# Product 1 of the layers with 4096 inputs in one level, and another order of stores, loads and sums

**Trace summary.** How to read it: one execution, slowest core, us unless ns; L and a number is a source line. 1 busy time by engine, 2 the same in 40 slices (tenths; PEclk the granted TensorE clock), 3 DMA queues, 4 the chain that set the end, 5 groups by cost and what they waited for, 6 DMA issues and landing times.

```text
span 1803.1 us, 31745 instructions; the slowest of 8 cores (1786.2 to 1803.1 us)
## 1 busy us (share of the span) xinstructions
PE 1705.9 (95%) x10131; PEld 1006.0 (56%) x10248; DVE 1226.8 (68%) x1833; ACT 362.5 (20%) x743; POOL 129.7 (7%) x176
## 2 busy tenths in 40 slices
PE   5899999999999998998999998999999989879898
PEld 3466666666666445655665445666665446534565
DVE  6787777777777877666676766555556765456664
ACT  5122233333444100000000011222221001100111
POOL 0000000000000000000000000000000111101111
PEclk9999999999999999999999999999999999989999
DMA  9444455555473647766779456666669688976885
GB/s 295 139 132 162 163 165 164 164 164 164 141 232 142 202 156 224 233 199 211 228 242 307 161 150 201 226 220 220 219 216 314 140 168 234 256 200 140 214 208 111
DMA packets 91455, 352.91 MB, mean 196 GB/s; under 512 B 10528, under 2 KB 10528, under 8 KB 88096
## 3 DMA queue, kind: packets, MB, share of 16 engines
q1 hardware_dynamic: 66240, 250.64, 44.4%
q0 software_dynamic: 24512, 91.76, 18.8%
q10 hardware_dynamic: 544, 8.48, 1.4%
HBM read 273.24 MB, written 85.98 MB: 199 GB/s over the span
## 4 chain that ended last, share of the span: by engine, by line
PE 84%; DMA 9%; DVE 3%; issue 2%; DVEq 0%; SPq 0%; ACT 0%; ACTq 0%
PE ps L717 56%; PE ps L755 27%; DMA sW<-TS 4%; DMA TS<-sW 2%; DMA sW<-W 2%; PE ps L689 2%; DMA sF<-X 1%; DVE sST L934 0%; DVE sW L995 0%; DVE sW L1054 0%; DVE sW L1081 0%; DVE sW L1013 0%; DVE sF L1064 0%; PE ps L673 0%; DVE sM L1118 0%
## 5 line engine op out<-in xcount | busy, mean ns | idle before, releaser
L717 PE MATMUL ps<-sF,sW 128*128 128x512 bf16 (+1 forms) x5115 | 1177.8, 381 | 25.0 <-DVE sW L995 12.0
L717 PEld LDWEIGHTS ps<-sF,sW 128*128 128x128 f16 x5232 | 513.6, 98 | 576.5 <-issue 32.6
L755 PE MATMUL ps<-sF,sW 128*128 128x256 f16 (+1 forms) x3512 | 442.5, 275 | 30.2 <-DVE sW L995 25.3
L755 PEld LDWEIGHTS ps<-sF,sW 128*128 128x128 f16 x3512 | 346.0, 99 | 128.3 <-issue 34.6
L755 PE MATMUL ps<-sW 128*128 128x256 bf16 x1248 | 163.5, 277 | 16.1 <-DMA sW<-TS 16.0
L755 PEld LDWEIGHTS ps<-sW 128*128 128x128 f16 x1248 | 123.7, 99 | 49.2 <-issue 18.9
L980 DVE TENSOR_TENSOR sW<-sW 128x1024 f16<-128x1024 f16 x230 | 149.2, 682 | 0.1
L1054 DVE TENSOR_TENSOR sW<-sW 128x1024 f16<-128x1024 f16 x208 | 136.7, 686 | 7.5 <-DVE sW L995 0.5
L1000 DVE TENSOR_TENSOR sW<-sW 128x2048 f16<-128x2048 f16 x48 | 58.8, 1224 | 115.5 <-PE ps L717 115.5
L1559 ACT ACTIVATE ps<-ps 128x256 f32<-128x256 f32 x118 | 43.4, 368 | 400.3 <-PE ps L755 353.0
L1113 DVE TENSOR_TENSOR sM<-ps,sM 128x512 f32<-128x512 f32 x94 | 64.4, 685 | 61.0 <-ACT sM L1582 46.0
(11 more groups left out here) (65 smaller groups left out, 824.0 us busy)
## 6 DMA issues: line engine op xcount, KB each, us to landing
sW<-W SPq DMA_DIRECT2D x128, 512.0 KB, 5.5
sW<-TS SPq DMA_DIRECT2D x120, 512.0 KB, 5.6
sW<-WC SPq DMA_DIRECT2D x64, 512.0 KB, 4.4
TS<-sW SPq DMA_DIRECT2D x36, 512.0 KB, 8.9
sW<-WX SPq DMA_DIRECT2D x32, 512.0 KB, 4.6
sW<-WZ SPq DMA_DIRECT2D x32, 512.0 KB, 4.6
sW<-WO SPq DMA_DIRECT2D x32, 512.0 KB, 8.5
OUT<-sM POOLq DMA_DIRECT2D x62, 256.0 KB, 6.4
```

Of the source, the lines that this page charges most:

```text
L717: mm = e.matmul(ps[bank][:], w[:, k * 128:(k + 1) * 128], x[:, k * TH:(k + 1) * TH], start=(m in (5, 2, 1) and k == 0), stop=(k == nk - 1) ...
L755: mm = e.matmul(ps[bank][:, lo:lo + 256], w[:, k * 128:(k + 1) * 128], x[:, k, :], start=(start and k == 0), stop=(k == n - 1), skip_group ...
```

**Old kernel.**

| what | value |
|---|---|
| time, median of 3 runs | 1811.15 us (1811.14 to 1813.67) |
| the profiled execution's own time | 1804.69 us |
| its span on the slowest core | 1803.1 us |
| busy: TensorE / VectorE / ScalarE / GpSimd | 95% / 68% / 20% / 7% of the span |
| weight loads of TensorE (beside the matmuls) | 56% of the span |
| DMA over the span | 352.91 MB, mean 196 GB/s |
| layer conv_w, 690 to 1072 us | TensorE busy 360.63 us, granted clock 0.98, DMA share 0.69 |
| layer W2, 1072 to 1450 us | TensorE busy 369.06 us, granted clock 0.99, DMA share 0.71 |
| layer W_out, 1450 to 1640 us | TensorE busy 164.00 us, granted clock 0.94, DMA share 0.85 |
| layer W3, 1640 to 1803 us | TensorE busy 149.49 us, granted clock 0.97, DMA share 0.72 |

**Computes.**

```python
def attn(h):                       # W_in [8192, 2048], conv_w [4096, 4096], W_out [2048, 4096]
    x, z = split(h @ W_in.T)       # 4096 columns each
    x = x @ conv_w.T
    return (x * D * silu(z)) @ W_out.T      # D [4096]; the delta branch has no effect on the output

def ffn(h):                        # W1 [4096, 2048], W2 [4096, 4096], W3 [2048, 4096]
    h = relu(h @ W1.T + b1)
    h = relu(h @ W2.T + b2)
    return h @ W3.T + b3

xn = layernorm(x)                  # x [1, 8192, 2048], float32
out = x + attn(xn) + ffn(xn)
```

**Change tried.** Product 1 of the four layers with 4096 inputs is no longer cut a second time (`DEEP`); its inner weight sums, token sums, stores and loads are left out. On SyncE the stores of new token sums, the weight loads and the token loads stand in another order, and one weight load waits for other events. The block loads of the next layer, issued by GpSimd for two of the layers and by SyncE for the last, are issued by ScalarE for all three. On VectorE the token sums of products 5 and 2 are made at other places, `sum_2(n0)` of a layer's first pair comes before two closings, and the inner token sums of the first layers (`x_inner_sums`) come earlier; TensorE waits there for single sums instead of all four.

```diff
-DEEP = (5, 2, 1)
+DEEP = (5, 2)
+IN_ORDER = {1: 1, 3: 2, 2: 3, 4: 4}
...
+SUM_USES = [(Q1, 5)]
+for _q in range(G16 // 2, QL + 1):
+    SUM_USES += [(_q, 1)] if nested(1, _q) else []
+    SUM_USES += [(_q + 1, 5), (_q + 1, 2)] if _q < QL and nested(5, _q + 1) else []
...
         def sync_program(e):
...
-                if q == BASE[6] // 2 - 1:
-                    load_last("21")
...
+                if xn and made(UNO[(N, 5, 2)]):
+                    store_sum(UNO[(N, 5, 2)])
+                    store_sum(UNO[(N, 5, 3)])
                 if N <= QL:
                     e.wait_ge(s_m[7], done(g0))
                     load_block(2 * N + 1, 3)
...
+                new = xn and made(UNO[(N, 5, 2)])
                 if M <= QL:
                     e.wait_ge(s_m[6], done(g1))
                     load_block(2 * M, 0)
-                new = xn and made(UNO[(N, 5, 2)])
                 if new:
-                    store_sum(UNO[(N, 5, 2)])
-                    store_sum(UNO[(N, 5, 3)])
                     store_sum(UNO[(N, 2, 2)])
                 if xn:
                     refill(UNO[(N, 5, 2)])
                 if M <= QL:
-                    e.wait_ge(s_m[7], done(g1))
+                    whole(e, 1, g1)
+                    e.wait_ge(s_w[6], done(g1))
+                    e.wait_ge(s_w[7], done(g1))
                     load_block(2 * M, 1)
-                    load_block(2 * M + 1, 0)
-                    load_block(2 * M + 1, 1)
                 if xn:
-                    refill(UNO[(N, 5, 3)])
                     if new:
                         store_sum(UNO[(N, 5, 4)])
+                    refill(UNO[(N, 5, 3)])
                     refill(UNO[(N, 2, 2)])
+                if M <= QL:
+                    load_block(2 * M + 1, 0)
+                if xn:
                     if new:
                         store_sum(UNO[(N, 2, 3)])
                     refill(UNO[(N, 5, 4)])
...
+                if M <= QL:
+                    e.wait_ge(s_m[7], done(g1))
+                    load_block(2 * M + 1, 1)
...
         def pool_program(e):
...
-                for s in (4, 5):
-                    if p == BASE[s] - 3:
-                        stored(BASE[s - 1] - 1)
-                        whole(e, 5, BASE[s] - 1)
-                        load_blk(s, "22")
...
         def tensor_program(e):
...
-                e.wait_ge(s_ws[m], 4 * nth(m, q) - (4 - i if q > Q1 else 0))
+                e.wait_ge(s_ws[m], 4 * nth(m, q) - 4 + (i if q > Q1 else IN_ORDER[i]))
...
-                    e.wait_ge(s_xt[m], x_count(m, q, i if q > Q1 else 4))
+                    e.wait_ge(s_xt[m], x_count(m, q, i if q > Q1 else IN_ORDER[i]))
...
         def vector_program(e):
...
             w_sum(3, 5)
             w_sum(3, 2)
+            e.wait_ge(s_norma, 4)
+            x_inner_sums(5)
+            x_inner_sums(2)
+            e.wait_ge(s_f[1], 4)
+            x_inner_sums(1)
             make_d(2)
...
                     close6(g1)
                     if N <= QL:
                         sum_5(n1)
+                        sum_2(n0)
                         form_3(s + 1)
                     close7(g0)
                     close7(g1)
                     if N <= QL:
-                        sum_2(n0)
                         sum_2(n1)
...
-                    if new:
-                        token_sum(N, 2, 1)
-                        token_sum(N, 2, 2)
                     sum_6(g1)
                     close7(g0)
                     make_e(g1)
-                    if new:
-                        token_sum(N, 5, 4)
                     sum_7(g1)
                     sum_2(n0)
+                    if new:
+                        token_sum(N, 2, 1)
                     close6(g1)
                     if xn:
                         inner_12(N, 5)
-                    if new:
-                        token_sum(N, 2, 3)
                     sum_2(n1)
                     if xn:
                         inner_sum(N, 2, 1)
                     close7(g1)
+                    if new:
+                        token_sum(N, 2, 2)
+                        token_sum(N, 5, 4)
                     if xn:
                         inner_sum(N, 2, 2)
                         inner_22(N, 5)
                         inner_sum(N, 2, 3)
                         inner_sum(N, 2, 4)
                     if new:
-                        token_sum(N, 2, 4)
+                        token_sum(N, 2, 3)
                     if xn:
                         inner_12(N, 2)
+                    if new:
+                        token_sum(N, 2, 4)
...
         def scalar_program(e):
...
+            def load_next(s, b):
+                o = BLK[b] * 8192
+                e.dma_start(block(s, b), dram[SRC[s]][:, o:o + 8192]).then_inc(s_next[b], 16)
...
+                if N in QFIRST:
+                    e.wait_ge(s_m[4], done(g1))
+                    load_next(s, "21")
...
+                    if before:
+                        load_next(s, "22")
...
+                if before:
+                    e.wait_ge(s_m[3], done(n1))
+                    load_next(s, "12")
+                    whole(e, 2, n1)
+                    load_next(s, "11")
```

More of the change, by code:

```diff
@@ L245, in build_program @@
         s_blk = {b: sem(f"blk{b}") for b in BLK}
-        s_last = {b: sem(f"last{b}") for b in BLK}
+        s_next = {b: sem(f"next{b}") for b in BLK}
         s_z = [sem(f"z{i}") for i in range(3)]
@@ L407, in whole, with landed @@
                 e.wait_ge(s_m[m], plain(m, g))
+        def landed(e, s, b):
+            if s == 3:
+                e.wait_ge(s_blk[b], 16)
+            else:
+                e.wait_ge(s_next[b], 16 * (s - 3))
         def sync_program(e):
@@ L450, in load_block @@
                 e.dma_start(blk(g, i), dram[WNAME[layer(g)]][:, c0:c0 + 2048]).then_inc(s_wr[WSLOT[(g, i)]], 16)
-            def load_last(b):
-                o = BLK[b] * 8192
-                e.dma_start(block(6, b), dram[SRC[6]][:, o:o + 8192]).then_inc(s_last[b], 16)
             def store_sum(n):
@@ L545, in sync_program @@
                     refill(UNO[(N, 2, 4)])
-                if q == BASE[6] // 2 - 2:
-                    whole(e, 2, BASE[6] - 1)
-                    load_last("11")
             for u, b in enumerate(("22", "11")):
@@ L705, in product @@
                     e.wait_ge(s_w[m], done(g))
[L706 to L709, removed]
+                if first and m in (5, 2) and s >= 3:
+                    landed(e, s, {5: "22", 2: "11"}[m])
                 for k in range(nk):
@@ L1039, in inner_sum @@
                 n = nth(m, q)
[L1040 to L1046, removed]
+                k, mm = SUM_USES[SUM_USES.index((q, m)) - 1]
                 e.wait_ge({1: s_ia, 2: s_ib, 3: s_ic, 4: s_ic}[i][mm], nth(mm, k))
@@ L1208, in blocks @@
                 for b in bs:
[L1209 to L1212, removed]
+                    landed(e, s, b)
             stats(0)
@@ L1277, in vector_program @@
             pieces(0, 7, 2)
-            e.wait_ge(s_norma, 4)
-            x_inner_sums(5)
             w_sum(4, 5)
@@ L1286, in vector_program @@
             w_sum(5, 2)
-            x_inner_sums(2)
             close7(2)
@@ L1296, in vector_program @@
             inner_12(2, 2)
-            e.wait_ge(s_f[1], 4)
-            x_inner_sums(1)
             w_inner_sums(2, 1)
@@ L1705, in scalar_program @@
                 xn = N <= QL and nested(5, N)
+                s = layer(g0) + 1
                 out_21(g0)
@@ L1722, in scalar_program @@
                 out_11(g1)
+                before = N + 1 in QFIRST
+                if before:
+                    for g in range(BASE[s - 1] - 3, BASE[s - 1]):
+                        e.wait_ge(s_st[g % 3], st_val(g))
                 if xn:
```

**After the run.** The kernel after takes 1750.16 us (median of 4 runs, 1748.72 to 1750.52); the kernel before took 1811.14 us in the same comparison (1809.58 to 1813.67). Executions in which one die ran at a lower clock are left out of all times and ratios here.

The account below looks back on a forecast made before the run. TensorE was taken to bound the layers with 4096 inputs, while also waiting there. Terms of +16 - 35 - 12 - 3 = -34 us gave 1777 us, range 1756 to 1802 us.

Parts of the forecast that it names:

- Added matmuls: Layers with 4096 inputs: product 1 as two plain products, 6.9 instead of 6.1 us, for 20 pairs adds 16 us.
- Waits given back: TensorE's waits from 690 us on, for late weight sums, token sums and first weight sums: 35 of some 53 us return.
- 25.3 us for the late weight sum: TensorE's wait in four places for a weight sum that VectorE makes late; most of it was expected to go.
- 16.0 us for token loads: TensorE's wait for token sums coming back from DRAM; most goes, as their loads now precede two of three weight loads.
- Its reason: VectorE's 25.3 us before buffers still being stored mostly go through six sums in four buffers, early stores and weight sums ahead.
- Layer ends: TensorE's 12.0 us for a layer's first weight sums hang on block and weight transfers and mostly stay.
- Slow clock: Matmuls run slow after such waits, 16 in 3.57 instead of 1.91 us; some 12 us come back.
- Start: At the kernel's start, inner token sums move into idle VectorE time; about 3 us come back.

**Why the prediction was right in direction and wrong in size.**

The main cause of the 61 us is a chain in two in-order programs. In the kernel before, VectorE made a token sum into a ring buffer whose previous content was still being stored, because SyncE's queue issued that store late; the weight sum that TensorE needs next stood behind that token sum. VectorE stood 25.3 us, TensorE 25.3 us in four places; of the 49 us of waits that the change took away, this is the largest part. With both orders put back and all else kept, the chain returned (22.1 us in four places) and the kernel took 0.9932 of the time before; with only the queue's order put back 0.975, with only VectorE's order put back 0.9689, with both new 0.9661. So the two orders carry 2.7 of the 3.4 percentage points, some 49 of the 61 us; of the 31 us of waits that came back with them on the slowest core the chain was 22.1, late token loads 7.1 and the weight sum of product 6 3.6 us, less 1.9 us of other waits that went. Each order alone breaks the chain: an early store frees the buffer, and a weight sum placed ahead no longer stands behind the wait.

*Added matmuls, +16 us: the size is borne out by the blocks' durations.* In the kernel after six plain products run back to back from 709.17 to 729.89 us, 3.45 us each, so a pair's product 1 takes 6.9 instead of 6.1 us, for 20 pairs. No run took the matmuls alone. One level alone in the kernel before gave 0.9981 (0.9942 to 1.002): the 16 us and what the missing loads gave back nearly cancel.

*Waits given back, forecast 35 of 53 us: this is the step that failed in size.* The forecast took back most of the 25.3 us for the late weight sum and of the 16.0 us for token loads, and almost nothing else. These two fell to 0 and 4.6 us: 36.7 us back, close to the 35. Too low were two others. The waits for the first weight sums of a layer, which the forecast let stand, fell from 12.0 to 5.7 us. And a fourth kind, 6.1 us in four places for the weight sum of product 6, stood in the trace but in no term of the sum; it went too, with 0.4 us for an inner sum new. All in all 59.4 us became 10.7 us, 49 us back, 14 more than forecast. The fourth kind has two causes: with one level alone in the old orders it was 3.6 us, so product 1's second level made part of it, and with VectorE's order alone put back in the kernel after it was 3.7 us, so the token sums that stand ahead of it in that order made the rest.

*Its reason was half right.* The prediction gave "six sums instead of nine in four buffers" first, and then the early stores and the weight sums placed ahead. With one level alone in the old orders VectorE still stood 28.4 us for stores: the number of sums was not the cause of that wait. It mattered for another: with the new orders and product 1 still in two levels, nine sums, TensorE waited 26.0 us for token loads on the slowest core, with six sums 4.6 us. So the level pays for its matmuls only beside the new orders, by the loads that it leaves out; the new orders with product 1 still in two levels took 1776.81 and 1785.36 us, against 1750.16 us; no interval stands behind that difference.

*Layer ends, forecast "mostly stays": wrong in size.* The forecast hung these 12.0 us on block and weight transfers. VectorE's timeline bears the weight transfers out, before and after (the last change of layer, with the matmuls that waited):

```profile
1606.55 1.22 DVE L995 TENSOR_TENSOR sW<-sW 128x2048 f16<-128x2048 f16 x1 [12.17 <-DMA sW<-W]
1607.92 2.29 PE L717 MATMUL ps<-sF,sW 128*128 128x512 bf16 x5 [9.67 <-DVE sW L995]
```

```profile
1549.78 1.23 DVE L986 TENSOR_TENSOR sW<-sW 128x2048 f16<-128x2048 f16 x1 [9.83 <-DMA sW<-W]
...
1555.46 1.29 DVE L1145 TENSOR_TENSOR sM<-ps,sM 128x512 f32<-128x512 f32 x2
...
1556.54 5.30 PE L708 MATMUL ps<-sF,sW 128*128 128x512 bf16 x16 [4.85 <-DVE sM L1145]
```

The 4.8 us for a closing (VectorE's last addition to a block of an output tile, L1145) are the same wait under another name: the closing now stands behind the moved weight sum, and that one stood 9.83 us for its weights. Why 5.7 us are left and not 12.0 is not shown. With the block loads on GpSimd and SyncE again it was 5.7 us as well. Over the cores these waits were 7.3 to 12.5 us in the kernel before and 6.0 to 9.2 us with one level alone in it, and at most 6.9 us in every other kernel run here. All of those have the weight sum ahead of the closings, one has the full token loads, one the old issuers and one both old orders. That points to the moved sum, which was not undone alone.

*Slow clock, forecast 12 us, came out at about 19 us.* TensorE's busy time fell by 2.8 us with 16 us of matmuls added. After a wait of 5.75 us the kernel before ran 16 matmuls in 3.57 us where 1.91 us is usual, and the next 8 in 1.84 where 1.04 us is usual: 2.4 us for one wait at half the clock, 1.2 instead of 2.4 GHz. The granted clock was 0.50 from 706.1 to 711.2 us, over these 24 matmuls, and 1.00 from 711.2 to 716 us. "TensorE: Matmul & The Clock Gate" of the Trainium skill says in Part 1, "The HAM clock gate", that the throttled state is the default and activity releases it; these two stretches agree. As a second estimate, the missing share of the clock times the span is 31 us before (0.983 of 1803.1 us) and 9 us after (0.995 of 1748.4 us), 22 us less with the waits themselves counted in. The 12 us were meant for 35 us of waits; at the same rate 49 us of waits make 17 us, so most of this miss follows from that of the waits.

*Start, forecast 3 us: borne out in size.* Two waits of 4.7 us together for inner weight sums at 79 and 86 us are absent from the trace of the kernel after; other waits before 600 us grew, so that their sum fell by 2.8 us (25.5 to 22.7 us on the slowest cores). No run isolates this part.

*Sum.* +16 - 49 - 19 - 3 = -55 us, the 54.7 us by which the spans of the two profiled runs differ; as the 19 us come from the busy time with the 16 us put in, this shows that the terms together cover the difference, not that each is right. 6 us more lie between the profiled run of the kernel before and its median, and no trace explains them. Against the forecast's terms the miss is 14 us of waits (6 at the layer ends, 6 for the weight sum of product 6, 2 in the two kinds that were priced) and 7 us of slow clock that went with them.

**What to carry to other kernels.**

When an engine waits for a sum, look at what the maker of the sum stood for one instruction earlier in its own program: here the weight sum was innocent and the instruction ahead of it waited for a store. Such a chain can be cut at either end, by issuing the store earlier or by placing the needed work ahead of the one that waits; undoing one cut alone will then not bring the wait back, so undo both before calling a part worthless. More arithmetic on the bounding engine can pay where it takes away loads that come back late; in this kernel it did so only after the larger wait was gone. And give every line of the waits view a term in the sum: the one left out here cost 6 us of the miss.

**What the runs showed of the hardware that was not expected.**

The slow matmuls after waits: some 49 us of waits went and some 19 us of matmul time with them, 0.4 us for each us of waiting on average. In the run with the new orders and product 1 in two levels, the blocks after three waits of different length (timeline of TensorE):

```profile
988.86 1.86 PE L746 MATMUL ps<-sW 128*128 128x256 bf16 x8 [8.16 <-DMA sW<-TS]
...
1365.95 1.87 PE L746 MATMUL ps<-sW 128*128 128x256 bf16 x8 [2.99 <-DMA sW<-TS]
...
1568.88 1.86 PE L746 MATMUL ps<-sW 128*128 128x256 bf16 x8 [11.05 <-DMA sW<-TS]
```

And in the kernel after:

```profile
901.90 1.03 PE L746 MATMUL ps<-sW 128*128 128x256 bf16 x8 [1.32 <-DMA sW<-TS]
```

The block took 1.86 to 1.87 us after 2.99, 8.16 and 11.05 us of waiting, and 1.03 us, as without a wait, after 1.32 us. The slow clock does not end with that block. From the block's start on, the granted clock was 0.67 over 4.5 us behind the wait of 2.99 us, 0.65 over 6.6 us behind 8.16 us and 0.63 over 6.6 us behind 11.05 us, and 1.00 in the stretches after that. The missing share times the stretch gives an estimate of the time lost: 1.5, 2.3 and 2.4 us. The loss grew far less than the wait, so by these rows three waits of 3 us cost more beyond their own length than one of 9 us.

The first block alone can also mislead. In the kernel before, after a wait of 2.29 us, it ran at nearly its usual 1.04 us, and the 16 plain matmuls behind it took 5.27 us, where 3.62 us is usual:

```profile
771.78 1.11 PE L755 MATMUL ps<-sW 128*128 128x256 bf16 x8 [2.29 <-DMA sW<-TS]
772.68 5.27 PE L717 MATMUL ps<-sF,sW 128*128 128x512 bf16 x16
```
